# A three-layer graph network kernel rewritten: tiles of 128 consecutive nodes, straight-line program, edge sums added ahead of the last product

## The edit

The helper classes and loops go; all passes are written out instruction by instruction, and waits are on constants. A node tile holds 128 nodes of a block of 256 consecutive ones, so there are 79 tiles (the last with 16 nodes). TensorE transposes two tiles ahead of the product instead of one; PSUM has three slots for transposes and three for products (before two and four). In pass A ScalarE evacuates the product and GpSimd adds the bias (before, VectorE did both at once); VectorE makes three of the four terms of a relation's matrix (before, ScalarE made two and VectorE two, and GpSimd added the halves). The store ring of A and C has three buffers (before two). The edges are sorted by type through 40 small indirect writes into a DRAM table and one read, where TensorE one-hot products did it.

Pass F: uses the 48 tiles and the 0/1 matrices of B and D; it doesn't multiply by the last matrix. It gathers rows, normalizes and scales them, merges rows of equal target by one f32 matmul and scatter-adds the merged rows (516 wide, with the sum of weights in column 512). Pass Z then adds a node's sums (GpSimd) to its own normalized row, and multiplies the result once. Scatter-adds of all three passes still wait for the one before.

```diff
-    for k in range(-lead, unroll):
-        step(0, k)
-    with eng.Fori(1, tiles // unroll - 1) as i:
-        for k in range(unroll):
-            step(i, k)
...
-    NT = 80
-    XS, OS = 4, 2
+    GROUPS = -(-N // (GT * P))
+    NT = GT * (GROUPS - 1) + 1
+    XS, OS, GS, MS, AS, PS, TS, ZS = 4, 3, 8, 4, 4, 3, 3, 3
...
-                        hold(target_put, ep.number * ET + t + 1)
-                        if ep is Fp:
-                            hold(evac_v, ep.evac0 + t + 1)
-                        else:
-                            hold(evac_s, ep.evac0 + t + 1)
-                        if isinstance(t, int) and t == 0:
-                            ready()
-                        else:
-                            hold(added, 16 * (ep.number * ET + t))
-                        pool.indirect_dma_start(
-                            sums, bass.IndirectOffsetOnAxis(ap=index_now[:, k % U, 1:2], axis=0),
-                            msgs[:, k % MS, 0:sum_width], None, compute_op=ALU.add).then_inc(added, 16)
+                pool.wait_ge(evac_s, evac_no(g))
+                if phase == 2:
+                    pool.wait_ge(weight_put, t + 1)
+                if t >= 2:
+                    pool.wait_ge(landed_at[t % 2], landed(phase, t - 2))
+                if t >= 1:
+                    pool.wait_ge(landed_at[(t - 1) % 2], landed(phase, t - 1))
+                pool.indirect_dma_start(target, bass.IndirectOffsetOnAxis(ap=idx_dst[:, t:t + 1], axis=0),
+                                        msgs[:, t % MS, 0:width], None, compute_op=ALU.add)\
+                    .then_inc(landed_at[t % 2], 16)
...
+            def gather_messages(g):
+                t = place_of(g)
+                evacuated(pe, g - ZS)
+                pe.wait_ge(same_cast, t + 1)
+                pe.wait_ge(wcol_put, t + 1)
+                pe.wait_ge(normed, norm_no(g))
+                if t >= 2:
+                    pe.wait_ge(weight_put, t - 1)
+                pe.matmul(psS[:, t % 2, 0:1], same32[:, t % 2, :], wcol[:, t:t + 1], start=True, stop=True)
+                pe.matmul(psZ[:, g % ZS, :], same32[:, t % 2, :], act[:, g % AS, :], start=True, stop=True)\
+                  .then_inc(product, 1)
...
+            def add_sums(g):
+                t = place_of(g)
+                q, j = group_of(g)
+                pool.wait_ge(g2_in[q % G2S], 16 * (q // G2S + 1))
+                pool.wait_ge(normed, norm_no(g))
+                pool.tensor_tensor(act[:, g % AS, :], act[:, g % AS, :], g2[q % G2S][:, j, 0:D], ALU.add)\
+                    .then_inc(with_sums, 1)
...
+            for s in range(F0 - 10, Z0 + 1):
+                if F0 <= s + 10 < Z0:
+                    gather(s + 10)
+                if F0 <= s - 1 < Z0:
+                    scatter(s - 1)
...
+            all_landed(sp, 2)
+            for q in range(G2S):
+                load_acc3(q)
```

More of the change, by code:

```diff
@@ L128, in gnn_kernel, with kind @@
-    assert ET == 48 and EC % U == 0 and R == NT // U - 2 and B == 4
+    XS, OS, GS, MS, AS, PS, TS, ZS = 4, 3, 8, 4, 4, 3, 3, 3
+    X2S, G2S, Z2S = 10, 5, 4
+    assert EP * EC == E and EP <= P and 0 < REST <= P and KC == 4 and B == 4 and R == 8
+    assert ET * P >= E + R * (P - 1) - P and ET % 2 == 0
+    A0 = 0
+    B0 = A0 + NT
+    C0 = B0 + ET
+    D0 = C0 + NT
+    F0 = D0 + ET
+    Z0 = F0 + ET
+    END = Z0 + NT
+    def kind(g):
+        return "ABCDFZ"[sum(g >= first for first in (B0, C0, D0, F0, Z0))]
@@ L137, in gnn_kernel @@
[L137 to L141, removed]
+    acc3 = nc.dram_tensor("acc3", (ROWS, WIDE), F32, kind="Internal").ap()
+    table = nc.dram_tensor("table", (P * ET, 4), I32, kind="Internal").ap()
+    dst_row = nc.dram_tensor("dst_row", (ET, P), F32, kind="Internal").ap()
@@ L205, in gnn_kernel @@
[L205 to L216, removed]
@@ new lines, in gnn_kernel @@
+        dst_in = [sem(f"dst_in{h}") for h in range(2)]
+        landed_at = [sem(f"landed{n}") for n in range(2)]
+        go = sem("go")
+        pool_const = sem("pool_const")
+        cleared = sem("cleared")
+        setup = sem("setup")
+        counted = sem("counted")
+        prefixed = sem("prefixed")
+        rows_known = sem("rows_known")
+        rels_known = sem("rels_known")
+        sources_known = sem("sources_known")
+        dst_known = sem("dst_known")
+        dst_turned = sem("dst_turned")
@@ new lines, in evacuated, with all_landed, block_at @@
+        def evacuated(eng, g):
+            if kind(g) in "CZ":
+                eng.wait_ge(evac_v, evac_no(g))
+            else:
+                eng.wait_ge(evac_s, evac_no(g))
+        def all_landed(eng, phase):
+            for n in range(2):
+                eng.wait_ge(landed_at[n], landed(phase, ET - 2 + n))
+        def block_at(g):
+            first, layer = (A0 + 10, 0) if g < B0 else (C0 + 4, 1)
+            n = (g - first) // 2
+            if g < first or (g - first) % 2 or n >= BLOCKS:
+                return None
+            return layer * BLOCKS + n
@@ new lines, in block_slices, with basis_slot @@
+        def block_slices(n):
+            layer, m = n // BLOCKS, n % BLOCKS
+            return layer, m // R, m % R
+        def basis_slot(n):
+            return (n // R) % 2
+        SORT, PREFIX, DEG = 2, 4, 6
+        RECORDS = 5
+        record_tile = [RECORDS + c + c // 8 for c in range(EC)]
+        REC_LOAD = record_tile[-1] + 2
+        CHUNK0 = REC_LOAD + 11
+        chunk_order = list(range(CHUNKS // 2, CHUNKS)) + list(range(CHUNKS // 2))
+        PAIRS_END = CHUNK0 + CHUNKS + 2
+        assert PAIRS_END <= B0 and CHUNK0 + CHUNKS // 2 <= B0 - 10
@@ L532, in done_z @@
[L532 to L540 removed]
+                  .then_inc(biases_in, 16)
+            load_basis(0)
@@ new lines, in _ @@
+            sp.wait_ge(normed, norm_no(A0 + NT - 1))
+            all_landed(sp, 0)
+            for q in range(XS):
+                load_acc1(q)
+            sp.wait_ge(turned, turn_no(C0 + GT - 1))
+            load_acc1(XS)
+            for q in range(GROUPS):
+                ahead = q + XS + 1
+                if ahead < GROUPS:
+                    sp.wait_ge(turned, turn_no(C0 + GT * (ahead - XS) + 1))
+                    load_acc1(ahead)
+                if q in (14, 22):
+                    n = BLOCKS // R + (14, 22).index(q)
+                    sp.wait_ge(summed, R * (n + 1))
+                    load_basis(n + 2)
+                sp.wait_ge(dis_put, q + 1)
+                sp.wait_ge(evac_v, evac_no(C0 + GT * q + width_of(q) - 1))
+                target, parts = nodes(acc2, q, WIDE)
+                sp.dma_start(target, oring[0:parts, q % OS, 0:width_of(q), :]).then_inc(stored[q % OS], 16)
+                if q + XS < GROUPS:
+                    load_own(q + XS)
@@ new lines, in _ @@
+            all_landed(sp, 1)
+            sp.wait_ge(product, F0)
+            for t in range(FIRST_GATE, ET):
+                if t % 4 == 3 and t // 4 < X2S:
+                    load_x2(t // 4)
+            all_landed(sp, 2)
+            for q in range(G2S):
+                load_acc3(q)
+            for q in range(G2S, G2S + 2):
+                sp.wait_ge(wsum_done, q - G2S + 1)
+                sp.wait_ge(with_sums, GT * (q - G2S) + GT)
+                load_acc3(q)
+            for q in range(GROUPS):
+                ahead = q + G2S + 2
+                if ahead < GROUPS:
+                    sp.wait_ge(wsum_done, ahead - G2S + 1)
+                    sp.wait_ge(with_sums, GT * (ahead - G2S) + GT)
+                    load_acc3(ahead)
+                sp.wait_ge(finished, GT * q + width_of(q))
+                target, parts = nodes(out, q, D)
+                sp.dma_start(target, xring[0:parts, q % Z2S, 0:width_of(q), :]).then_inc(out_stored[q % Z2S], 16)
+                if q + X2S < GROUPS:
+                    load_x2(q + X2S)
@@ new lines, in _ @@
+            for s in range(A0 - 1, C0 + 1):
+                if s in record_tile:
+                    put_record(record_tile.index(s))
+                if s == IOTA_LATE:
+                    pool.iota(iota_i, pattern=[[1, P]], base=0, channel_multiplier=0).then_inc(iota_put, 1)
+                if 0 <= s - 2 < B0 and closes(s - 2):
+                    add_bias(s - 2)
+                if s >= 3 and block_at(s - 3) is not None:
+                    low_of_block(block_at(s - 3))
+                if 0 <= s - CHUNK0 - 1 < CHUNKS:
+                    pairs(s - CHUNK0 - 1)
+                if B0 <= s + 10 < C0:
+                    gather(s + 10)
+                if B0 <= s - 1 < C0:
+                    scatter(s - 1)
@@ new lines, in _ @@
+            for s in range(C0 - 4, F0 + 1):
+                if C0 <= s + 4 < D0 and (s + 4 - C0) % GT == 0:
+                    bias_own((s + 4 - C0) // GT)
+                if C0 <= s < D0 and (s - C0) % GT == 0:
+                    put_dis((s - C0) // GT)
+                if s - 3 >= C0 and s - 3 < D0 and block_at(s - 3) is not None:
+                    low_of_block(block_at(s - 3))
```

(219 more changed lines are left out.)

1684 lines of the change are left out of this document (748 added, 936 removed).

## The program it belongs to

```python
def _rel_graph_conv(h, src, dst, etypes, norm, basis, comp, bias, loop_w, apply_relu):
    hb = jnp.einsum('nd,bdo->bno', h, basis)             # 4 basis matrices
    coef = comp[etypes]                                  # 8 edge types
    m = sum over b of coef[:, b, None] * hb[b][src]
    m = m * norm[:, None]
    out = jax.ops.segment_sum(m, dst, num_segments=n) + bias + h @ loop_w
    return relu(out) if apply_relu else out

h = relu(layernorm(x))
h = _rel_graph_conv(h, ..., basis0, comp0, bias0, loop0, True)
h = _rel_graph_conv(h, ..., basis1, comp1, bias1, loop1, False)
x = x + h
h = relu(layernorm(x))
# last layer: edges and a self loop per node, dis = rsqrt(1 + number of edges leaving a node)
out = relu(segment_sum(dis[row] * dis[col] * (h @ W.T + b)[row], col))
return x + out
```

## Baseline

| | us |
|---|---|
| three runs | 1643.59, 1644.94, 1647.81 |
| span of the profiled execution | 1647.9 |
| TensorE matmul busy | 1302.5 (79%) |
| VectorE busy | 1014.8 (62%) |
| ScalarE busy | 849.2 (52%) |
| GpSimd busy | 908.2 (55%) |
| chain that ended last: scatter-adds into the tables in flight | 33% |
| the same chain: matmuls of the products (psZ) | 18% |

### One profiled run, no edit

How to read it: one execution, slowest core, us unless ns; L and a number is a source line. 1 busy time by engine, 2 the same in 40 slices (tenths; PEclk the granted TensorE clock), 3 DMA queues, 4 the chain that set the end, 5 groups by cost and what they waited for, 6 DMA issues and landing times.

```text
span 1647.9 us, 28436 instructions
## 1 busy us (share of the span) xinstructions
PE 1302.5 (79%) x6836; PEld 670.7 (41%) x6837; DVE 1014.8 (62%) x2085; ACT 849.2 (52%) x1517; POOL 908.2 (55%) x957
## 2 busy tenths in 40 slices
PE   5999999966676559999998676760866686899997
PEld 4554444433332225555544333320433333445553
DVE  8899999654544217888743434411655554688885
ACT  3566666644444214444435433331645554788885
POOL 0244444355555336777855555544455543777787
PEclk9999999999889769999999999995898988999999
DMA  8666667666555447787755555544455644777784
GB/s 259 207 230 225 228 227 237 202 136 159 94 95 88 78 127 246 232 250 248 248 198 90 90 89 89 91 75 78 91 116 116 131 80 87 244 241 250 234 268 134
DMA packets 114915, 272.29 MB, mean 165 GB/s; under 512 B 12896, under 2 KB 12896, under 8 KB 114854
## 3 DMA queue, kind: packets, MB, share of 16 engines
q1 hardware_dynamic: 84390, 200.06, 37.2%
q0 software_dynamic: 30464, 71.50, 24.7%
HBM read 152.21 MB, written 119.31 MB: 165 GB/s over the span
## 4 chain that ended last, share of the span: by engine, by line
DMA 40%; PE 23%; issue 19%; DVE 7%; POOL 5%; ACT 3%; POOLq 1%; SPq 1%; DVEq 0%; ACTq 0%
DMA acc<-edge_ring,index_now 33%; PE psZ L1267 18%; DMA rel_w<-acc 4%; PE psT L1300 3%; DMA acc<-oring 2%; DVE edge_ring L1082 2%; POOL xring L708 1%; POOL combined L621 1%; DVE actT L1114 1%; PE psS L1255 1%; POOL xring L714 1%; ACT edge_ring L761 1%; DVE stats L1130 1%; PE psT L1333 1%; DVE oring L1155 1%
## 5 line engine op out<-in xcount | busy, mean ns | idle before, releaser
L1267 PE MATMUL psZ<-node_w,actT 128*128 128x512 f16 x3360 | 794.5, 388 | 29.5 <-DVE actT L1114 20.4
L1267 PEld LDWEIGHTS psZ<-node_w,actT 128*128 128x128 f16 x3360 | 330.0, 100 | 395.3 <-issue 52.9
L604 POOL DMA_INDIRECT acc<-edge_ring,index_now x136 | 218.5, 1607 | 341.3 <-DMA acc<-edge_ring,index_now 223.9
L746 ACT ACTIVATE actT<-psT 128x512 f16<-128x512 f32 x376 | 223.0, 593 | 322.8 <-PE psT L1300 230.0
L1267 PE MATMUL psZ<-rel_w,actT 128*128 x1152 | 303.8, 420 | 36.4 <-issue 34.5
L1114 DVE TENSOR_TENSOR actT<-psT,actT 128x512 f16<-128x512 f32 x296 | 201.9, 682 | 211.4 <-ACT actT L746 211.3
L1184 DVE BATCH_NORM_STATS2 stats<-xring 128x6 f32<-128x512 f32 x88 | 60.7, 690 | 232.2 <-DMA xring<-acc,index_now 123.3
L1267 PEld LDWEIGHTS psZ<-rel_w,actT 128*128 128x128 f16 x1152 | 121.3, 106 | 186.7 <-issue 98.4
L838 ACT ACTIVATE act<-xring,nmean,rstd 128x512 f32<-128x512 f32 x88 | 71.4, 811 | 143.3 <-DVE nmean L1103 143.3
L621 POOL TENSOR_TENSOR combined<-edge_ring 128x512 f32<-128x512 f32 x64 | 81.2, 1269 | 108.5 <-DVE edge_ring L1082 108.5
L1082 DVE SCALAR_TENSOR_TENSOR edge_ring<-basis,comp,edge_ring 128x512 f32<-128x512 f32 x128 | 134.4, 1090 | 10.1 <-ACT edge_ring L761 10.0
(11 more groups left out here) (146 smaller groups left out, 1874.9 us busy)
## 6 DMA issues: line engine op xcount, KB each, us to landing
acc<-oring SPq DMA_DIRECT2D x40, 516.0 KB, 5.3
rel_w<-acc SPq DMA_DIRECT2D x40, 516.0 KB, 4.0
acc<-oring SPq DMA_DIRECT2D x40, 512.0 KB, 2.8
acc<-zeros SPq DMA_DIRECT2D x40, 512.0 KB
xring<-acc SPq DMA_DIRECT2D x40, 512.0 KB
xring<-in_x SPq DMA_DIRECT2D x40, 448.0 KB
gring<-in_x SPq DMA_DIRECT2D x40, 448.0 KB
gring<-acc SPq DMA_DIRECT2D x20, 512.0 KB, 5.0
```

Of the source, the lines that this page charges most:

```text
L604: pool.indirect_dma_start(sums, bass.IndirectOffsetOnAxis(ap=index_now[:, k % U, 1:2], axis=0), msgs[:, k % MS, 0:sum_width], None, comput ...
L746: sc.activation(actT[:, k % 2, 0, :], psT[:, k % 2, :], ACT.Relu if pp is C else ACT.Copy)\
L1267: last = pe.matmul(psZ[:, k % ZS, :], actT[:, s, part, c * P:(c + 1) * P], weights(half, c), start=(c == 0 and part == 0 and half == 0), s ...
```

## A guess before measuring

It took scatter-add round trips to bound the three edge passes and TensorE, 3.03 us a tile at best, the node passes: 1645 + 46 - 25 - 30 - 10 - 5 + 6 = 1627 us, range 1580 to 1680.

## Measured

The edit cost 4.0% of the run time.

The rewritten kernel took 1710.85 us (1708.66 to 1715.45), the kernel before 1644.98 us in the same comparison: ratio 1.0403, 95% interval 1.0383 to 1.0422. It is slower by 66 us. The profiled execution of after spans 1707.7 us (before 1647.9), 59.8 us more.

What follows compares the result with a forecast made beforehand.

Steps and rivals of the forecast that it cites:

- Eight more scatter-adds, +46 us: Pass F: the change adds eight scatter-adds at 5.75 us each, +46 us, the main cost.
- The 40 products that F no longer makes: Pass F: the 40 dropped products lie in the shadow of the scatters and give nothing.
- Pass A 30 us shorter, B's first scatter-add at 285 us: Pass A: 79 tiles at 3.1 us, some 25 us to start, 15 us to the first scatter: 285 against 316.7, -30 us.
- The prediction's opposite case: Scatters keep 5.75 us, VectorE holds A and C at the old pace: about 1685 us; chance of slower 0.28.
- Scatter-adds at 5.55 us instead of 5.75, -25 us: Passes B, D, F: written out with gathers between, 5.55 us a scatter; 0.17 us x 144 scatters, -25 us.
- Pass C 10 us shorter: Pass C: three store buffers and transposes two tiles ahead bring 273 us to 263, -10 us.
- F's start 5 us earlier: From D's last landing to F's first scatter, 22.9 us: no product in front of it now, -5 us.
- Z 6 us longer: Pass Z must wait for F's sums before multiplying: 260 us against about 254, +6 us.

Runs made afterwards that it cites:

- Both edits together: Rewritten kernel with pass A's products evacuated with their bias by VectorE and F's last eight scatter-adds left out: 1625.12 us, ratio 0.9914 to the kernel before.

## Review

### Why the prediction was wrong

The prediction was 1627 us, faster; measured were 1710.85 us, slower by 66. The main cause has two parts that add. First, pass F scatter-adds 48 tiles instead of 40, one after the other at 5.8 us: with eight left out the kernel took 1672.2 us, 38.7 us less. Second, pass A's bias add was moved to GpSimd: while GpSimd adds, VectorE operations with two inputs in SBUF stand still (an addition that takes 0.74 us alone took up to 4.0 us), and VectorE sets the pace of that pass. With the evacuation and the bias back on VectorE the kernel took 1672.0 us, 38.8 us less, and with the adds left out altogether 1663.2 us. Both edits together gave a ratio of 0.9914 to the kernel before. The first part was in the prediction and the second wasn't. Pass A came 62 us behind its forecast, and 25 us that shorter round trips were to save didn't come; together that is about the 84 us between 1627 and 1711.

Point by point:

- **Eight more scatter-adds, +46 us: right.** F grew by 47.3 us in the profile. The 40 products that F no longer makes gave nothing, as they had lain in the shadow of the scatter-adds: TensorE is busy for 108.4 us in F against 164.4 before, at a granted clock of 0.51 (its lower level, 1.2 GHz, nearly throughout) against 0.89, and the period is 5.79 us against 5.77.
- **Pass A 30 us shorter, B's first scatter-add at 285 us: wrong, and the step that failed most.** It came at 346.6 us, against 316.7 before, 62 us behind the forecast. The step took 79 tiles at 3.1 us, TensorE's pace. VectorE set the pace: 126.00 us busy of 126 us between 84 and 210 us, 40.00 of 40 between 258 and 298, and from 84 to 222 us the chain that ended last is made of its instructions alone. The step counted the work that the change moves between engines as if the engines ran side by side. Leaving out GpSimd's 40 adds of 2.36 us shortened the time by 47.7 us though VectorE's instructions stayed the same. Without them the first scatter-add started at 299.6 us, so even then 285 was 15 us too early. In that run the chain is TensorE's up to about 200 us. From 203.7 to 222.8 us it is the write of the sorted targets (4.45 us) and, behind it on the same queue, a load of x (12.37 us); the rewritten kernel has the same two at 231.8 us (5.78 and 12.47 us), and the kernel before has none. After that come VectorE's comparisons and additions. The queue's order wasn't tried by itself.
- **The prediction's opposite case** had VectorE holding A and C at the old pace, 1685 us. Its own terms (eight scatter-adds and Z's later start) add to 1645 + 46 + 6 = 1697 us. It named the engine but not the reason, and stopped at the old pace; A became 30 us slower than that, and C faster.
- **Scatter-adds at 5.55 us instead of 5.75, -25 us: wrong.** B, D and F run at 5.76, 5.74 and 5.79 us (before 5.72, 5.81 and 5.77). The 5.49 us that the step rested on was read wrongly: from the start at 541.3 us to that of B's last scatter-add, at 585.7, there are eight periods of 5.56 us, and the rest up to 590.7 is the last one's landing, 4.9 us, and not a period. These eight have no gathers between them; the step put their shortness down to the loop being written out. With 40 gathers of F left out its period fell to 5.61 us, in a single run.
- **Pass C 10 us shorter: right in direction, too small.** 18.0 us, with its bias adds on GpSimd in both kernels. VectorE is held up here too (96 term additions of 1333 ns on average), but TensorE is busy for 249.70 of the 254.8 us and sets the pace, so little should hang on it; neither that nor which part of the change gives the 18 us was tried.
- **F's start 5 us earlier: wrong, 0.2 us.** The gathers ahead of it are issued one per 1.25 us (before 1.44), and F's first scatter-add still comes 22.6 us behind D's last landing.
- **Z 6 us longer: 2.3 us.** The first product starts at 1461.0 us, 9.7 us behind F's last landing, where 10 were allowed for. Z also has one tile less, and the sums are added ahead of the product instead of behind it; what each is worth wasn't tried.

The Trainium skill, "SBUF — State Buffer", section "Who interferes with whom", says that a VectorE instruction with two SBUF inputs contends with a GpSimd instruction that reads SBUF, and that one with at most one SBUF input doesn't, unless it runs in one of VectorE's 2-port modes. By that rule, the traces agree: the term additions, the comparisons and the 128x2 steps (two SBUF inputs) went up to 3.99, 5.03 and 4.00 us, while the evacuation that reads PSUM and one SBUF tile stayed at 655 ns beside GpSimd's remaining work. Three conversions with one SBUF input were held too (3.06, 2.26 and 1.67 us); no run here shows in which mode they ran. The same page says, under "SBUF: two separate sides", that the one that starts first holds the ports for the whole instruction. The trace has the case that costs more: at 301.8 us a VectorE step was held through three GpSimd instructions in a row, 2.38, 1.17 and 0.93 us. One record doesn't fit the order of starts: the comparison of 5.03 us is recorded from 309.85 us, GpSimd's add from 310.12, and it was the comparison that waited, until 0.43 us after the third instruction.

### What to carry to other kernels

Before an elementwise operation is moved to GpSimd, list what VectorE does beside it: here a VectorE instruction with two SBUF inputs was charged up to all that was left of GpSimd's run, whatever its own size. 52 us of VectorE work saved cost 38.8 us of time. Ask also which engine sets the pace: in pass A, with VectorE busy throughout, the hold-ups cost time; in pass C, with TensorE busy for 98%, the pass got shorter with the same hold-ups in it. An engine that the profile shows as 100% busy may be waiting; compare the mean duration of a line with its shortest one. And in a chain of serial round trips count the trips: a tile less arithmetic in their shadow gives nothing, a trip more costs all of its 5.8 us.

### What the runs showed that was not expected

- A 128x2 operation of 0.14 us took 4.00 us beside GpSimd's adds, and VectorE's additions averaged 1312 ns in pass A against 773 ns without GpSimd's bias adds, with the same instructions.
- A scatter-add's period depends a little on gathers between them: 5.79 us in F with them, 5.61 us in a single run with 40 of them left out.
- Writing the program out with constant waits didn't shorten the round trips: 5.72 to 5.81 us in the loops, 5.74 to 5.79 us without loops.
- TensorE's granted clock averages 0.855 over the span, against 0.925 before. Most of that is pass F, where TensorE is busy for only 39% of the time and the clock is 0.51. It cost F nothing. The clock is back at 1.00 from 1462.9 us on, 1.9 us after Z's first product began.
